# Head 1's weight split moved to buffers of its own, and a new order of the work in front of the second expert block

**Profile.** How to read it: one execution, slowest core, us unless ns; L and a number is a source line. 1 busy time by engine, 2 the same in 40 slices (tenths; PEclk the granted TensorE clock), 3 DMA queues, 4 the chain that set the end, 5 groups by cost and what they waited for, 6 DMA issues and landing times.

```text
span 707.0 us, 13671 instructions
## 1 busy us (share of the span) xinstructions
PE 665.2 (94%) x4480; PEld 621.7 (88%) x4480; DVE 512.1 (72%) x1208; ACT 464.1 (66%) x1024; POOL 304.6 (43%) x192
## 2 busy tenths in 40 slices
PE   3999976899999999999999999999999998789997
PEld 2788866789999999999999999999999998668886
DVE  5766553477787968878696787869778788766654
ACT  6455643677786776877677787867778676544442
POOL 4175623345354543635354354534445430204662
PEclk9999997999999999999999999999999999989999
DMA  6392000000000000000000000000000001006500
GB/s 199 103 241 68 1 1 22 2 23 8 24 31 9 24 7 22 7 28 24 7 22 7 22 12 25 22 7 22 7 0 7 8 1 47 1 0 183 147 31 30
DMA packets 18320, 25.79 MB, mean 36 GB/s; under 512 B 2704, under 2 KB 10096, under 8 KB 18288
## 3 DMA queue, kind: packets, MB, share of 16 engines
q1 hardware_dynamic: 18288, 25.38, 12.3%
HBM read 24.26 MB, written 1.11 MB: 36 GB/s over the span
## 4 chain that ended last, share of the span: by engine, by line
PE 80%; DVE 8%; ACT 5%; issue 3%; POOL 2%; DMA 1%; DVEq 0%; SPq 0%; POOLq 0%; ACTq 0%
PE ps L1164 19%; PE ps L1293 14%; PE ps L1260 13%; PE ps L1187 10%; PE ps L1268 8%; PE ps L1343 6%; PE ps L1219 5%; PE ps L1319 3%; POOL ff_h L494 1%; DVE pT_lo L933 1%; ACT srow L678 1%; DVE x L1057 1%; DVE bn L821 1%; DVE pT_lo L994 1%; DMA qT_hi<-cw_dram 1%
## 5 line engine op out<-in xcount | busy, mean ns | idle before, releaser
L994 DVE TENSOR_TENSOR pT_lo<-ps,pT_hi 128x512 fp32r<-128x512 f32 (+1 forms) x192 | 101.7, 551 | 72.0 <-ACT pT_hi L685 71.9
L479 POOL TENSOR_TENSOR sq<-qkv 128x1024 f32<-128x1024 f32 x32 | 60.6, 1894 | 159.4 <-ACT qkv L586 159.4
L586 ACT ACTIVATE qkv<-ps 128x384 f32<-128x384 f32 x128 | 62.5, 489 | 93.9 <-PE ps L1164 87.9
L1260 PE MATMUL ps<-kT,qT_hi 128*128 128x512 f32 (+3 forms) x384 | 109.5, 367 | 5.7 <-DVE qT_lo L999 3.5
L678 ACT ACTIVATE srow<-srow,neg_max 128x128 f32<-128x128 f32 (+7 forms) x128 | 99.3, 775 | 21.6 <-DVE neg_max L983 20.9
L983 DVE CUSTOM_DVE_ANT_0 srow<-ps,alibi 128x128 f32<-128x128 f32 (+7 forms) x128 | 96.3, 753 | 5.9 <-issue 5.9
L485 POOL TENSOR_TENSOR qkv<-qkv,qk_r 128x1024 f32<-128x1024 f32 x32 | 60.7, 1898 | 79.7 <-ACT qk_r L699 79.7
L1164 PE MATMUL ps<-w_hi,xT_hi 128*128 128x384 f32 x256 | 89.1, 348 | 5.6 <-ACT qkv L586 2.9
L685 ACT ACTIVATE pT_hi<-ps 128x512 fp32r<-128x512 f32 (+1 forms) x192 | 86.1, 483 | 8.1 <-PE ps L1268 7.5
L1293 PE MATMUL ps<-pT_lo,v_hi 128*128 128x256 f32 x320 | 90.1, 282 | 0.0
L1293 PE MATMUL ps<-pT_hi,v_hi 128*128 128x256 f32 x320 | 90.0, 281 | 0.0
(11 more groups left out here) (172 smaller groups left out, 1700.6 us busy)
## 6 DMA issues: line engine op xcount, KB each, us to landing
raw<-w_qkv SPq DMA_DIRECT2D x16, 384.0 KB, 2.9
raw<-w_proj SPq DMA_DIRECT2D x16, 128.0 KB, 2.0
qT_hi<-cw_dram SPq DMA_DIRECT2D x8, 256.0 KB, 5.9
qT_lo<-cw_dram SPq DMA_DIRECT2D x8, 224.0 KB, 5.2
raw<-w_down SPq DMA_DIRECT2D x2, 768.0 KB, 6.4
x<-x_in SPq DMA_DIRECT2D x2, 512.0 KB, 4.0
qT_lo<-cw_dram SPq DMA_DIRECT2D x8, 128.0 KB, 4.6
qT_lo<-cw_dram SPq DMA_DIRECT2D x4, 256.0 KB, 4.2
```

What stands on the lines that cost most here:

```text
L479: pool.tensor_tensor(sq[:, :, :], qk, qk, ALU.mult).then_inc(s_sq, 1)
L586: act.activation(qkv[:, tb, :], ps[:, M_BANK + tb % 2, 0:3 * D], ACT.Copy).then_inc(s_row, 1)
L994: dve.tensor_tensor(pair_part(pT_lo, t, b0, nb), chunk_bank(t, c, nb), pair_part(pT_hi, t, b0, nb).bitcast(F32), ALU.subtract).then_inc(s_ ...
L1260: last = pe.matmul(out_, a[:, par, q], b[:, par, k], start=n == 0, stop=n == 2)
```

**Old kernel.**

| | before |
|---|---|
| time, median of 3 runs | 710.05 us (709.17 to 710.82) |
| time of the profiled execution | 708.75 us |
| its span | 707.0 us |
| mean granted clock of TensorE | 0.988 |
| busy TensorE | 665.2 us (94%) |
| busy VectorE | 512.1 us (72%) |
| busy ScalarE | 464.1 us (66%) |
| busy GpSimd | 304.6 us (43%) |
| chain that ended last, TensorE's share | 80% |

**Computes.**

```python
x = x + 0.5 * ffn(layernorm(x))      # router: top 2 of 8 experts, and 1 shared expert, 176 wide each
x = x + attn(layernorm(x))           # rmsnorm on q, k and y; alibi bias; softmax; projection
x = x + 0.5 * ffn(layernorm(x))
# ffn:  scores = sqrt(softplus(x @ gate_w.T)); cw = scores where scores + gate_b is among the top 2, else 0
#       y = sum_e (cw_e * silu(x @ w1_e.T) * (x @ w3_e.T)) @ w2_e, and the shared expert with weight 1
```

**Change tried.** Head 1's weights get buffers of their own, two stretches of kT that lie unused then (`W_SECOND`). ScalarE makes their high part before the stream's second half of the attention norm, and GpSimd, in VectorE's place, the low part behind its first scaling. GpSimd's v_lo of head 0 moves in front of its second scaling, and TensorE's second score row of head 0 behind the first of the last four projections. For the second expert block, the logits of the first half move in front of everything else, the transposes of the second half follow, the first product of the first up-projection stands before the second half's logits and the second product behind them. VectorE writes the second low part of the first half behind its normalisation, and gates the first unit behind the copy of the logits; ScalarE copies the first logits before it writes the second half's high parts, and does the first silu behind them.

```diff
+        W_SECOND = [kT[:, k, 1, 0:CC * 3 * D].rearrange("p (c d) -> p c d", c=CC) for k in range(2)]
...
+        def weights_of(n):
+            return W_SECOND if isinstance(n, int) and n == 1 else (w_hi, w_lo)
...
             def split_w(n, slot):                                  # GpSimd
                 pool.wait_ge(s_whi, n + 1)
-                pool.tensor_tensor(w_lo[:, :, :], wraw[:, slot, :, :], w_hi[:, :, :].bitcast(F32), ALU.subtract)\
+                hi, lo = weights_of(n)
+                pool.tensor_tensor(lo[:, :, :], wraw[:, slot, :, :], hi[:, :, :].bitcast(F32), ALU.subtract)\
                     .then_inc(s_wlo, 1)
...
             square_qk(0, 0)
             scale_qk(0, 0)
+            split_w(1, 1)
             square_qk(0, 1)
-            scale_qk(0, 1)
             pool.wait_ge(s_vhi, 1)
             pool.tensor_tensor(v_lo[:, 0, :, :], qkv[:, :, 2 * D:3 * D], v_hi[:, 0, :, :].bitcast(F32), ALU.subtract)\
                 .then_inc(s_vlo, 1)
+            scale_qk(0, 1)
             run_heads(pool, body)
...
                 if f == 1:                                         # ScalarE, ffn
-                    copy_logits(1)
                     act.preload_act_table_set("natural_log_exp_and_others")
...
             def split_w(n, slot, use):                             # ScalarE
                 act.wait_ge(s_w[slot], 16 * (use + 1))
-                need(act, s_qkv, TB * n)
-                act.activation(w_hi[:, :, :], wraw[:, slot, :, :], ACT.Copy).then_inc(s_whi, 1)
+                if isinstance(n, int) and n == 1:
+                    act.wait_ge(s_down, 2 * JT)
+                else:
+                    need(act, s_qkv, TB * n)
+                act.activation(weights_of(n)[0][:, :, :], wraw[:, slot, :, :], ACT.Copy).then_inc(s_whi, 1)
...
             x_hi(1, M_BANK + 1, half_of(qT_hi, 0, 0), q_scale)
+            split_w(1, 1, 0)
             stream_hi(3)
             exp(0, 0, 0)
             for tb in range(HB, TB):
                 qkv_row(0, tb)
                 if tb == HB:
                     exp(0, 0, 1)
-            split_w(1, 1, 0)
             values_hi(0, 0)
...
             act.preload_act_table_set("silu_and_others")
+            copy_logits(1)
+            stream_hi(5)
             silu(1, 0)
-            stream_hi(5)
             ffn(1)
...
-            def stream_lo(m):                                      # VectorE
-                for c in range(CC):
+            def stream_lo(m, columns=range(CC)):
+                for c in columns:
...
                 dve.tensor_copy(lgT[:, HT:T], ps[0:2 * E, G_BANK + 1, :]).then_inc(s_lg1, 1)
+                if f == 1:
+                    gated(1, 0)
...
-            dve.wait_ge(s_whi, 2)
-            dve.tensor_tensor(w_lo[:, :, :], wraw[:, 1, :, :], w_hi[:, :, :].bitcast(F32), ALU.subtract).then_inc(s_wlo, 1)
             qk_sum(0, 1)
...
-            stream_lo(4)
+            stream_lo(4, (0,))
             normalise(5)
+            stream_lo(4, (1,))
             stream_lo(5)
-            gated(1, 0)
             ffn(1)
...
-                if tb < 2:                                         # TensorE, project_qkv
+                if isinstance(n, int) and n == 1 and tb < 2:
+                    pe.wait_ge(s_row, TB - 1 + tb)
+                elif tb < 2:
                     need(pe, s_pjadd, 4 * (n - 2) - 1 + tb)
...
+                logits(0)                                          # TensorE, ffn
                 if f == 1:
-                    pe.wait_ge(s_xTlo, CC * 5)
-                    up(*units[0])
                     transpose_stream(5)
-                logits()
+                    product(A_BANKS[0], up_a, units[0][2], 0).then_inc(s_a, 1)
+                logits(1)
+                if f == 1:
+                    product(B_BANKS[0], up_b, units[0][2], 0).then_inc(s_b, 1)
+                logits_by_token()
...
             score(0, 0, 0)
-            score(0, 0, 1)
             for tb in range(HB, TB):
                 project_qkv(0, tb)
+                if tb == HB:
+                    score(0, 0, 1)
             run_heads(pe, body)
```

More of the change, by code:

```diff
@@ L1160, in project_qkv @@
                 last_of = 3 * CC - 1
+                whi, wlo = weights_of(n)
                 m = 0
                 for c in range(CC):
-                    for a, b in ((xT_hi, w_hi), (xT_hi, w_lo), (xT_lo, w_hi)):
+                    for a, b in ((xT_hi, whi), (xT_hi, wlo), (xT_lo, whi)):
                         last = pe.matmul(ps[:, M_BANK + tb % 2, 0:3 * D], a[:, c, tb * P:(tb + 1) * P], b[:, c, :],
@@ L1169, in ffn, with logits, logits_by_token @@
             def ffn(f):
-                def logits():
+                def logits(half):
                     pe.wait_ge(s_gw, 2)
[L1172 to L1177, removed]
+                    pe.wait_ge(s_xTlo, CC * (4 * f + half + 1))
+                    for n, (c, part) in enumerate((c, part) for c in range(CC) for part in (xT_hi, xT_lo)):
+                        last = pe.matmul(ps[:, G_BANK + half, :], gw2[:, c, :], part[:, c, half_columns(half)],
+                                         start=n == 0, stop=n == 3)
+                    last.then_inc(s_lgT, 1)
+                def logits_by_token():
                     for tb in range(TB):
```

**Predicted.** The prediction took TensorE to set the pace in the heads, with waits for other engines at two seams. It summed 3.5 us saved less 0.1 us lost to 3.4 us, 710.05 to 706.6 us, range 705.3 to 708.2.

**After the run.** The kernel now needs 0.74% less time.

The kernel after took 705.48 us in the median (704.1 to 707.32), the kernel before beside it 710.02 us (709.0 to 713.47); the ratio is 0.9926, 95% interval 0.9904 to 0.9948, so 5.3 us faster by the ratio, 3.7 to 6.8 us by the interval.

The account below looks back on a forecast made before the run.

Parts of the forecast that it names:

- The first wait goes.: First seam: TensorE's 2.73 us wait for head 1's weight split disappears, the split being made about 10 us earlier.
- v_lo follows the squares directly, 119.7 instead of 124.2; the third block starts near 121.3.: First seam: v_lo ends at 119.7 us, not 124.2; head 1's third projection block starts near 121.3, not 124.84.
- 3.5 us saved: First seam: head 1's third projection block starts 3.5 us earlier, near 121.3 us instead of 124.84.
- the loop behind it has no other wait to take that back: Heads behind the first seam: no further wait there reduces the 3.5 us saved.
- these 0.2 us for the score row: First seam: moving score row 1 behind a projection gives perhaps 0.2 us.
- 3.5 - 0.1: Whole change: 3.5 us saved at the first seam less 0.1 us lost at the second, 3.4 us in all.
- I count 0.1 us lost: Second seam: second-half logits come some 0.4 us earlier, the product before the token transposes takes that back; 0.1 us lost.
- the way that the prediction named as the strongest to the other side: Second seam: longer idle holds TensorE at the lower clock, routing's delay exceeds the first seam's saving; kernel ends at 711.5 us.

**Why the prediction was right in kind and short in size.**

The direction and the place were right. The measured ratio means 5.3 us (710.02 times 0.0074; 3.7 to 6.8), the forecast was 3.4 us.

**Main cause.** At the passage from the first expert block to the heads TensorE waits less for the other engines. It stands idle there for 8.85 us in the trace before and 4.73 us after, from the start of the last transposes of the attention norm to head 0's fifth score row; with that seam's part of the change alone the kernel took 705.33 us beside 710.28, and with the part at the second expert block alone 710.98 us. The seam's gain needs GpSimd's new order, the low part of v (v_lo) ahead of the second scaling: with v_lo put back behind that scaling, and all else of the seam as changed, the kernel took 711.41 us. From the start of GpSimd's squares of head 0's second half to the start of head 1's third projection block it is 9.32 us before, 6.20 after, and 8.63 with v_lo put back.

**"The first wait goes."** It did (2.73 us to none), but by itself it is worth nothing that can be measured in the times, and 0.7 us in the trace (9.32 to 8.63). With only the early split TensorE's idle time moved to the later waits (2.40 us for a score row's minimum and 2.90 us for the row that waits for v_lo), and with a wait of 2.01 us put back into the kernel after, the time was not longer (705.88 us against 706.51). The waits stand in a row, and only the last to end sets the time.

**"v_lo follows the squares directly, 119.7 instead of 124.2; the third block starts near 121.3."** Right in mechanism: 119.4 and 121.4, once the 2.17 us by which that execution was late ahead of the seam are taken off. That 121.4 hits 121.3 so closely is partly luck. The squares began 0.3 us earlier than in before, and the score row's matmuls ahead of the third block took 1.45 us at the lower clock, where the forecast had 1.0. In the trace of the first seam alone, whose clock stayed up, they took 0.80 us.

**"3.5 us saved" at the first seam: the step that failed, by its size.** Up to the third block the forecast holds: the waits there fell by 3.35 us (2.73 + 0.11 + 2.91 = 5.75 to 2.40), and from the squares to the third block it is 3.8 us less where the clock stays up (9.32 to 5.56) and 3.1 where it falls (6.20). But the sum ends there. The prediction had put what lies behind at nothing ("the loop behind it has no other wait to take that back"). None takes it back, but one more gets shorter: the wait for qT_lo ahead of the fifth score row, 2.00 us before and 1.46 after. ScalarE's scaled copies of the transposes, on which qT_lo rests, begin 0.64 us behind those transposes instead of 1.20; by the timeline its rows and exponentials no longer stand bunched behind the wait for v_lo (0.64 us too with v_lo's order alone changed). The wait ahead of the first projection fell by 0.2 us too (1.10 to 0.88); these 0.2 us for the score row the prediction names, but its sum, 3.5 - 0.1, leaves them out. In place of 3.5 us the idle time of the whole seam fell by 4.1 us, against the trace of before, in which the clock stayed up between the waits. The sum also has no term for the clock at this seam, which moves the seam's length by 2.5 us among three traces with the same idle time (21.11 to 23.66 us).

**"I count 0.1 us lost" at the second seam.** The routing began 1.0 us later, not 0.1, counted from the transposes of the fifth half (12.8 us against 11.8). The start of the first logits was forecast well (TensorE waited 3.65 us instead of 2.15), but the work behind it ran longer at the lower clock, which came up at 623.5 us, 9.6 us after those transposes began, against 6.7 us before. This is, in small, the way that the prediction named as the strongest to the other side. Behind the routing 1.4 us came back (78.7 against 80.1), where before has a second stretch at the lower clock, from 635.5 to 638.9 us, that after lacks. One kernel with the old order had that form too (12.74 and 78.75), three had not, so the new order is not needed for it; whether it brings it about stays open. By times the part alone is 0.1% slower, interval 0.2% faster to 0.4% slower: it counts for nothing that can be seen. That the net came out near the forecast is luck, since neither the 1.0 us nor the 1.4 us was in it.

**The range.** The executions of the unchanged kernel spread from 705.4 to 715.7 us, wider than the forecast's 705.3 to 708.2. Part of that is the clock: one execution ran the logits of the first expert block at 0.43 us per matmul, another at 0.23, worth 1.74 us by the routing's first copy (19.73 against 17.99 us). The wait of 2.40 us that the change leaves is another such place: in both traces of after the clock fell behind it, which cost 1.4 and 1.6 us against the trace of the first seam alone, where it did not. In the old order such a fall cost nothing: with the first seam as before, the clock fell between the two waits in one of two traces, and the stretch was 26.29 and 26.48 us, since the wait for v_lo took up the slower work. Measured again, the kernel after was 2.8 us faster by the ratio (0.9960, so 0.6 to 5.0 us). Both intervals hold 4.1 us, the fall in idle time; why the first measurement came out at 5.3 is not shown, and it needs no cause beyond the spread.

**Left open.** In the traces the two parts of the seam's change add: from the squares to the third block the exchange of GpSimd's two statements alone saves 3.1 us (9.32 to 6.25), the early split alone 0.7, both together 3.8. By the times the exchange alone is worth 2.0 us in the medians (708.24 against 710.28; by the ratio 1.0, between 3.0 faster and 1.1 slower), the early split alone nothing, and the whole first seam 5.0 (2.6 to 7.5). The executions with both are on average 3.5 us faster than those with the exchange alone, with an interval of some 1.2 to 5.8 us. So by the times the early split may be worth more beside the exchange than the 0.7 us of the traces; why, no run shows. The second score row behind a projection was not run by itself.

**What to carry to other kernels.**

Waits that stand in a row don't add: here waits of 2.73 and 2.91 us went, one of 2.40 us came, and removing the first alone showed in no measured time. Follow each chain to the wait that ends last, and ask what the next one behind it is once it goes, and which waits further on get shorter. The cheap exchange of two statements on a side engine can carry most of what a trace shows, here 3.1 of 3.8 us, though by the times it did not carry most alone. On an engine that takes its instructions in order, put what another engine waits for ahead of what only a later step needs, above all where the engine would otherwise stand idle for a result (GpSimd's 1.91 us for the norm). And where the spread of a kernel's executions is as large as the gain, compare stretches between fixed instructions, best short ones that leave the clock's own changes out, and not spans; idle time alone misleads where slower work fills a wait.

**What the runs showed of the hardware.**

The clock's fall behind a wait is not told by the wait's length. Behind the same 2.40 us the granted clock was 0.50 in both traces of the kernel after and stayed at 1.00 in two others, that of the first seam alone and that with v_lo put back. Behind 2.73 us it stayed at 1.00 in the trace of before, and with the same code at this seam, in the kernel with only the second seam changed, it fell to 0.50 1.5 us later. The Trainium skill, page "TensorE: Matmul & The Clock Gate", section "What's actually happening", says that the clock is set by how busy the engine has recently been; the traces agree in that each low stretch told here followed idle time, and show besides that equal idle time has not always the same effect. In the first 23 us of a trace of after the granted clock's record says 1.00 even where the pace is that of the lower level; there the matmuls' distance (0.43 against 0.23 us) is to be read.

A VectorE subtraction beside GpSimd's work held GpSimd up, and seems to have been held up itself. In the kernel with only v_lo's order changed GpSimd's squares ran from 117.36 to 119.25 us, VectorE's w_lo (the low part of the weights, two inputs from SBUF) from 118.04 to 120.06, and v_lo from 119.21 to 122.32: w_lo ended 0.81 us after the squares, and v_lo took 3.11 us, 0.76 more than the 2.35 in the kernel after, where VectorE has no w_lo. In the kernel before, w_lo ended 0.81 us after the squares as well (118.22 against 117.41), and v_lo, which came later, took 2.34. The Trainium skill, page "SBUF — State Buffer", section "SBUF: two separate sides", says that the two engines share a pair of ports as an exclusive lock, held for a whole instruction, and that a VectorE operation with two SBUF inputs needs it. The trace agrees: w_lo gets through about 0.8 us after the squares let go, and v_lo loses about as much. What w_lo takes on VectorE beside an idle GpSimd no run here shows.
